# A two-layer adaptive transformer on one core: modulation made inside the stages, routing on logits, a fourth token buffer

## The edit

The setup stage is gone. Attention loads the small input and the columns' part of layer 0's modulation weights first, makes `silu` and four columns at once, and the other layer 0 vectors in a new step `rows`, put before the first `kT`. Layer 1's modulation is made in routing, and finished at the start of the expert stage. Routing searches the logits and takes the exponential of the 64 found. The expert stage has four token buffers in place of three, and TensorE waits for each gather by itself. The weights of attention are awaited in two groups, where each is used, and the last sequence's stores are issued from the step `h2`. The core of the diff:

```diff
 def attention_phase(nc, m):
     order = placed_order(ATTENTION_PLACE, ATTENTION_STEPS, attention_steps(), B)
+    order.insert(order.index(("kT", 0)), ("rows", 0))
...
             def _(sp):
+                def load_rows(b):
+                    for n, r in enumerate((ROW_GATE_A, ROW_SCALE_B, ROW_SHIFT_B)):
+                        sp.dma_start(rowb[:, b % 3, n, :], m.mod_rows[b:b + 1, r * C:(r + 1) * C].to_broadcast([P, C])).then_inc(rowb_loaded[b % 3], 16)
+
...
+                        if b >= 3:
+                            load_rows(b)
+                    if s[0] == "rows":
+                        sp.wait_ge(rows_final, 1)
+                        sp.dma_start(m.mod_rows[:, 0:4 * C], rows[:]).then_inc(rows_stored, 16)
+                        sp.wait_ge(rows_stored, 16)
+                        for b in range(3):
+                            load_rows(b)
...
-                    if s[0] == "h2T":
+                    if s[0] == ("h2T" if s[1] < B - 1 else "h2"):
...
+                sp.dma_start(cT[:], m.d["cT"]).then_inc(c_loaded, 16)
+                sp.dma_start(x_in[:, 0], m.d["x"][0:NT].rearrange("i p c -> p i c")).then_inc(in_loaded[0], 16)
+                sp.dma_start(wmod[:, :, 0:2 * C], m.d["wmod"][:, 0, :, 0:2 * C]).then_inc(mod_loaded[0], 16)
+                sp.dma_start(m.const[:, 0:C_NEGS], m.d["const"][:, 0:C_NEGS]).then_inc(const_loaded[0], 16)
+                for dst, name in early:
+                    sp.dma_start(dst[:], m.d[name]).then_inc(w_loaded[0], 16)
+                sp.dma_start(m.const[:, C_NEGS:C_END], m.d["const"][:, C_NEGS:C_END]).then_inc(const_loaded[1], 16)
+                sp.dma_start(wmod[:, :, 2 * C:6 * C], m.d["wmod"][:, 0, :, 2 * C:6 * C]).then_inc(mod_loaded[1], 16)
+                for dst, name in late:
+                    sp.dma_start(dst[:], m.d[name]).then_inc(w_loaded[1], 16)
...
+                    if s[0] == "rows":      # VectorE
+
+                        dve.wait_ge(const_loaded[0], 16)
+                        dve.wait_ge(const_loaded[1], 16)
...
+                        dve.wait_ge(row_fill, 1)
+                        dve.tensor_copy(rows[:], ps_row).then_inc(row_copy, 1)
...
+                    if s[0] == "rows":      # TensorE
+                        pe.wait_ge(mod_loaded[1], 16)
+                        for k in range(KC):
+                            for n in range(2):
+                                last = pe.matmul(ps_row[:, 2 * n * C:2 * (n + 1) * C], m.silu[:, 0, k, :],
+                                                 wmod[:, k, 2 * (n + 1) * C:2 * (n + 2) * C], start=k == 0, stop=k == KC - 1)
+                        last.then_inc(row_fill, 1)
...
-                pe.wait_ge(w_loaded, m.att_w_total)
+                pe.wait_ge(silu_ready, 1)
+                pe.wait_ge(mod_loaded[0], 16)
+                for j in range(4):
+                    for k in range(KC):
+                        last = pe.matmul(ps_col[:, j * B:(j + 1) * B], wmod[:, k, j * P:(j + 1) * P], m.silu[:, 0, k, :],
+                                         start=k == 0, stop=k == KC - 1)
+                last.then_inc(col_fill, 1)
+                pe.wait_ge(const_loaded[0], 16)
...
 def routing_phase(nc, m):
...
+                sp.dma_start(wmod[:], m.d["wmod"][:, 1]).then_inc(mod_loaded, 16)
...
+                first, last = m.att_sems[0].num, m.att_sems[-1].num
+                pool.sem_clear(range(first, last + 1))
...
-                dve.tensor_reduce(nmax[:], logits[:], AX_X, ALU.max, negate=True).then_inc(max_ready, 1)
-                dve.wait_ge(exp_ready, 1)
-                link(dve.reciprocal(total[:], total[:]))
-                link(dve.tensor_scalar(probs[:], probs[:], total[:, 0:1], None, ALU.mult))
                 for r in range(TOPK // 8):
                     part = slice(8 * r, 8 * r + 8)
-                    link(dve.max(out=vals[:, 0, part], in_=probs[:]))
...
+                    src = left if r else logits
+                    found = dve.max(out=top[:, part], in_=src[:])
...
+                    if r == 0:
+                        dve.tensor_scalar(nmax[:], top[:, 0:1], -1.0, None, ALU.mult).then_inc(max_ready, 1)
+                    if r == 1:
+                        dve.wait_ge(exp_ready, 1)
+                        link(dve.reciprocal(total[:], total[:]))
...
 def expert_phase(nc, m):
-    TOK, YS = 3, 2
+    TOK, YS = 4, 2
...
-        gathered = [sem(f"exp_tokens_gathered{s}") for s in range(TOK)]
+        gathered = [[sem(f"exp_tokens_gathered{s}_{i}") for i in range(4)] for s in range(TOK)]
...
-                    if k == 0 and tiles[0] == 0:
-                        pe.wait_ge(gathered[e % TOK], e // TOK * 64 + 64)
-                        if e:
-                            pe.wait_ge(t_act, e)
+                    if k == 0 and tiles[0] == 0 and e:
+                        pe.wait_ge(t_act, e)
...
                     for i in tiles:
+                        if k == 0:
+                            pe.wait_ge(gathered[e % TOK][i], e // TOK * 16 + 16)
...
+                gate(m.gate_row[:], rtmp[:, 0], rtmp[:, 1]).then_inc(row_final, 1)
+                for scale in (m.modT[:, 1, 2:4, :], m.modT[:, 1, 8:10, :]):
+                    link(dve.tensor_scalar(scale, scale, 1.0, None, ALU.add))
+                link(gate(m.modT[:, 1, 10:12, :], ctmp[:, 0], ctmp[:, 1]))
                 copy_tokens(0)
```

More of the change, by code:

```diff
@@ L34 @@
 HG = 4
-C_IDENT, C_NEGS, C_NEGT, C_KEEP, C_BD, C_SEQ, C_SGN, C_PARITY, C_ROPE = 0, 128, 256, 384, 512, 640, 641, 642, 644
-C_HEADS = C_ROPE + NT * 2 * HD
+C_IDENT, C_ROPE = 0, 128
+C_NEGS = C_ROPE + NT * 2 * HD
+C_NEGT, C_KEEP, C_BD, C_SEQ, C_SGN, C_PARITY, C_HEADS = (C_NEGS + n for n in (128, 256, 384, 512, 513, 514, 516))
 C_SPREAD = C_HEADS + KC * 32
@@ L70, in shape_constants @@
     c[:, C_PARITY + 1] = i // HD % 2 == 1
[L71 removed]
+    c[:, C_ROPE:C_NEGS] = rope_table().reshape(NT, P, 2 * HD).transpose(1, 0, 2).reshape(P, -1)
     for k in range(KC):
@@ L143, in index_of @@
     return {s: n for n, s in enumerate(steps)}, len(steps)
[L146 to L261, removed]
@@ L280, in sem @@
         def sem(name):
[L281 to L285, removed]
+            m.att_sems.append(ctx.enter_context(nc.semaphore(name)))
+            return m.att_sems[-1]
+        k6T = sb("k6T", [6 * HD + 3, 2, T], BF16)
+        v32 = sb("v32", [P, 2, NT, 32])
+        mhalf = sb("mhalf", [P, NT])
+        x_in = sb("x_in", [P, 3, NT, C])
+        wq = sb("wq_sb", [P, KC, C])
+        wkv = sb("wkv_sb", [P, KC, 3 * HD])
+        bq = sb("bq_sb", [P, KC])
+        bkv = sb("bkv_sb", [P, 3 * HD])
+        rope = sb("rope_sb", [P, 2, T])
+        wo = sb("wo_sb", [P, KC, C])
+        bo = sb("bo_sb", [P, C])
+        wg = sb("wg_sb", [P, KC, 32])
+        bg = sb("bg_sb", [P, 1])
+        early = ((wq, "wq"), (bq, "bq"), (wkv, "wkv"), (bkv, "bkv"), (rope, "rope"))
+        late = ((wo, "wo"), (bo, "bo"), (wg, "wg"), (bg, "bg"))
+        cT = sb("cT", [P, 2, KC, B])
+        wmod = sb("wmod", [P, KC, 6 * C])
+        eneg = sb("eneg", [P, 2, KC, B])
+        rows = sb("rows", [B, 4 * C])
+        rtmp = sb("rtmp", [B, 2, C])
+        ps_col = m.psum[:, 0, 0:4 * B]
+        ps_row = m.psum[0:B, 2:4, :].rearrange("b n f -> b (n f)")
+        c_loaded = sem("att_c_loaded")
+        mod_loaded = [sem(f"att_wmod_loaded{n}") for n in range(2)]
+        const_loaded = [sem(f"att_constants_loaded{n}") for n in range(2)]
+        w_loaded = [sem(f"att_weights_loaded{n}") for n in range(2)]
+        in_loaded = [sem(f"att_inputs_loaded{s}") for s in range(3)]
+        rowb_loaded = [sem(f"att_mod_rows_loaded{s}") for s in range(3)]
+        exp_done = sem("att_exp_done")
+        silu_ready = sem("att_silu_ready")
+        col_fill = sem("att_mod_cols_filled")
+        row_fill = sem("att_mod_rows_filled")
+        row_copy = sem("att_mod_rows_copied")
+        rows_final = sem("att_mod_rows_final")
+        rows_stored = sem("att_mod_rows_stored")
+        ready = sem("att_constants_ready")
         rowb = sb("rowb", [P, 3, 3, C])
@@ L363, in inputs, with mod_rows @@
         def inputs(b):
-            return in_loaded[b % 3], b // 3 * 64 + 64
+            return in_loaded[b % 3], b // 3 * 16 + 16
+        def mod_rows(b):
+            return rowb_loaded[b % 3], b // 3 * 48 + 48
         def last_use(b):
@@ L382, in step @@
                             sp.dma_start(x_in[:, b % 3], m.d["x"][b * NT:(b + 1) * NT].rearrange("i p c -> p i c")).then_inc(in_loaded[b % 3], 16)
-                        for n, r in enumerate((ROW_GATE_A, ROW_SCALE_B, ROW_SHIFT_B)):
-                            sp.dma_start(rowb[:, b % 3, n, :], m.mod_rows[b:b + 1, r * C:(r + 1) * C].to_broadcast([P, C])).then_inc(in_loaded[b % 3], 16)
+                        if b >= 3:
[6 more added lines that the diff above has]
+                            load_rows(b)
                     if s[0] == "qd":
@@ L442, in step @@
                         b = s[1]
+                        if b == 0:
```

(146 more changed lines are left out.)

20 lines of the change are left out of this document (11 added, 9 removed).

## What the kernel has to compute

```python
x = L0_attn_x                                                  # (8, 512, 256)
mod = (silu(L0_c) @ L0_wmod).reshape(8, 6, 1, -1)              # wmod (256, 1536)
sa, ca, ga, sb, cb, gb = (mod[:, n] for n in range(6))
ga = (2 * (ga >= 0) - 1) * maximum(abs(ga), 0.25)              # gb likewise
h = layernorm(x) * (1 + ca) + sa
x = x + ga * causal_attention(h)                               # 16 heads of 16, rope, one shared k and v
h = layernorm(x) * (1 + cb) + sb
x = x + gb * expert_choice_ffn(h)
...
mod = (silu(L1_c) @ L1_wmod).reshape(8, 6, 1, -1)              # the same six vectors
h = layernorm(x) * (1 + ca) + sa
x = x + ga * linear_attention(h)
h = layernorm(x) * (1 + cb) + sb
x = x + gb * coupling_ffn(h)

def expert_choice_ffn(x):                                      # 16 experts, 64 tokens each per sequence
    probs = softmax(x @ Wg + bg, over the tokens)
    vals, idx = top_k(probs of each expert, 64)
    tok = x[idx]
    h = relu(tok @ w1 + b1); h = relu(h @ w2 + b2); h = h @ w3 + b3
    return zeros.at[idx].add(h * vals)
```

## Where the time went without the edit

| | us |
|---|---|
| time, median of 3 runs | 1260.36 (1259.58 to 1262.72) |
| the profiled execution's own time | 1257.79 |
| its span | 1255.9 |
| TensorE busy | 1069.7 (85% of the span) |
| VectorE busy | 735.3 (59%) |
| ScalarE busy | 595.7 (47%) |
| GpSimd busy | 466.8 (37%) |

### One profiled run, no edit

How to read it: one execution, slowest core, us unless ns; L and a number is a source line. 1 busy time by engine, 2 the same in 40 slices (tenths; PEclk the granted TensorE clock), 3 DMA queues, 4 the chain that set the end, 5 groups by cost and what they waited for, 6 DMA issues and landing times. The chain is left out here.

```text
span 1255.9 us, 19876 instructions
## 1 busy us (share of the span) xinstructions
PE 1069.7 (85%) x6670; PEld 604.3 (48%) x6670; DVE 735.3 (59%) x1547; ACT 595.7 (47%) x1129; POOL 466.8 (37%) x692
## 2 busy tenths in 40 slices
PE   7369999999999998068898871899999992999997
PEld 5124445455454543035555540466666661455554
DVE  2166787787877783622322321677777762357756
ACT  0217676766767666012323221544444413867742
POOL 0246454463544511048887763433333201000000
PEclk8669999999999999579999995999999995999999
DMA  4044133351433311336666654011111004001101
GB/s 178 17 77 76 19 69 69 67 96 35 86 63 69 67 43 36 111 81 134 159 129 153 137 84 117 1 40 39 39 39 40 18 32 125 1 20 49 34 26 42
DMA packets 73124, 85.31 MB, mean 68 GB/s; under 512 B 12536, under 2 KB 67640, under 8 KB 72768
## 3 DMA queue, kind: packets, MB, share of 16 engines
q1 hardware_dynamic: 60736, 67.27, 20.9%
q0 software_dynamic: 12288, 16.79, 8.1%
HBM read 45.58 MB, written 25.47 MB: 57 GB/s over the span
## 5 line engine op out<-in xcount | busy, mean ns | idle before, releaser
L579 DVE TENSOR_REDUCE nmax<-psum 128x1 f32<-128x512 f32 (+3 forms) x352 | 215.4, 636 | 52.2 <-PE psum L771 46.7
L683 ACT ACTIVATE pT<-psum 128x512 f32<-128x512 f32 x320 | 181.1, 596 | 66.6 <-PE psum L790 36.6
L769 PE MATMUL psum<-k6T,q6T 96*128 96x512 bf16 (+3 forms) x512 | 128.3, 310 | 14.3 <-DVE nmax L579 10.0
L787 PE MATMUL psum<-q6T,k6T 99*128 99x512 bf16 x320 | 119.2, 382 | 1.1 <-ACT pT L683 0.9
L1008 POOL DMA_INDIRECT residual<-expert_y,idx_e x64 | 101.1, 1579 | 35.2 <-issue 17.6
L1404 DVE TENSOR_TENSOR l_scores<-psum,const_sb 128x512 f32<-128x512 f32 x128 | 79.4, 682 | 20.7 <-PE psum L1565 20.7
L771 PE MATMUL psum<-negs_bf,ident_bf 128*128 128x128 bf16 (+2 forms) x352 | 88.6, 252 | 0.0
L769 PEld LDWEIGHTS psum<-k6T,q6T 96*128 96x128 bf16 x512 | 45.8, 99 | 88.1 <-DVE nmax L579 55.1
L802 PE MATMUL psum<-pT,v 128*32 128x512 f32 x640 | 85.0, 604 | 0.0
L995 POOL DMA_INDIRECT expert_tokens<-router_input,idx_e x64 | 63.5, 993 | 54.3 <-POOLq L871 35.1
L1523 PE MATMUL psum<-l_hT,l_w 128*128 128x512 f32 x128 | 63.0, 615 | 0.8 <-ACT l_plus_one L1473 0.8
(11 more groups left out here) (262 smaller groups left out, 2246.1 us busy)
## 6 DMA issues: line engine op xcount, KB each, us to landing
q6T<-q_parts SPq DMA_DIRECT2D x96, 128.0 KB, 4.3
expert_w<-in_ew SPq DMA_DIRECT2D x16, 768.0 KB
x_in<-in_x SPq DMA_DIRECT2D x8, 512.0 KB, 4.0
residual<-x SPq DMA_DIRECT2D x32, 128.0 KB, 1.8
router_input<-h SPq DMA_DIRECT2D x32, 128.0 KB, 1.9
l_x<-residual SPq DMA_DIRECT2D x8, 512.0 KB, 4.2
x_dram<-l_x SPq DMA_DIRECT2D x32, 128.0 KB, 1.7
c_x<-x_dram SPq DMA_DIRECT2D x4, 1024.0 KB, 5.9
```

Of the source, the lines that this page charges most:

```text
L579: dve.tensor_reduce(nmax[:, i, u * nh:(u + 1) * nh], ps_s[:, n % SR, 0:nh * (i + 1) * P].rearrange("p (h k) -> p h k", h=nh), AX_X, ALU.ma ...
L683: act.activation(pT[:, n % PR].rearrange("p h t -> p (h t)"), ps_t[:, n % TR, :], ACT.Exp, scale=HD ** -0.5).then_inc(probs, 1)
L769: pe.matmul(out[:, a, :], q6T[0:6 * HD, b % 2, u * nh + a, i * P:(i + 1) * P], k6T[0:6 * HD, b % 2, 0:w], start=a == 0, stop=False, skip_g ...
L787: last = pe.matmul(out, k6T[:, b % 2, j * P:(j + 1) * P], q6T[:, b % 2, hg * 4:hg * 4 + 4, i * P:(i + 1) * P], start=True, stop=j < i)
```

## A guess before measuring

The prediction took one core's chain of stages as the bound, with GpSimd's queue pacing the experts. From 1260.4 us it took 29 (start), 2 (routing) and 12.4 (experts), giving 1217 us, range 1205 to 1231.

## Timing with the edit

The kernel now needs 3.5% less time.

The changed kernel takes 1218.15 us (median of 4 runs, 1216.56 to 1219.45) against 1260.41 us (median of 4 runs); the ratio is 0.9653, with a 95% interval of 0.9631 to 0.9674. The quotient of the two medians, 0.9665, lies within it. By the medians the gain is 42 us, and the time is near the 1217 us that were forecast.

What follows compares the result with a forecast made beforehand.

Steps and rivals of the forecast that it cites:

- the start: Setup and attention's start: 31.7 us go, 2.5 us taken back for SyncE's order, net 29 us less.
- The first transposes of attention: Start of attention: tokens land near 6 us, a 6.8 us chain from the statistics follows, transposes at 13 us, from 44.72.
- the price of the rows' store and loads in SyncE's order: Attention's ramp: store, landing and nine row loads ahead of the second sequence's tokens and Q's second half cost 2.5 us.
- Routing: Routing: first MAX8 starts when the logits land, 513.21 rather than 515.50; less a negation and a reciprocal, 2 us gained.
- The experts: Expert stage: GpSimd's queue sets the pace; fourth buffer moves one round of gathers into idle time; last scatter 744.5, gain 12.4 us.

## Afterwards

### Why the prediction was right, and where a step missed

The main cause of the 42 us is the start. With setup's work put back, and only the changes in routing and the experts kept, the kernel took 1245.61 us, a ratio of 0.9872 to the kernel before where the whole change has 0.9653: 27.6 us of the gain are the start. The rest lies in routing and the experts: 14 us by the traces, 16 by the ratio 0.9872.

The first transposes of attention were forecast at 13 us, after the tokens' landing and a 6.8 us chain from their statistics, for 44.72 before. They ran at 12.35. What held them before was setup's end on TensorE and the round trip of the rows, not the loads of weights, which had landed at 7.79 us. When setup made 4 of its 24 column blocks, with all loads and the round trip in place, the transposes ran at 34.30: 10.4 of the 32.4 us are the column blocks. The other 22 were not taken out in a run of their own. In the trace of that run they are the way of the rows: from the landing of the weights at 7.88 us, matmuls and VectorE's work to the store at 20.48, the store and the row loads to 27.52, and then the chain.

The step that missed is the price of the rows' store and loads in SyncE's order: I took 2.5 us for it, and mending the order won 5.3. The forecast named the wait for the tokens, but priced it at half of what it cost: it did not count how long the tokens travel among the transfers around them. The second sequence's tokens were issued at 42.23 us, and their statistics waited for them until 50.16, 7.9 us later, where such a load lands in 4.2 us at the median. The last of the nine row loads were still on their way, and six copies of Q's second half, which the same queue had held back, were issued right behind the tokens, from 42.71 us; they landed after 6.8 us at the median, where 4.6 is the median of all such copies. Between 46 and 50 us the DMA engines were full (share 1.10) while TensorE, VectorE and ScalarE did nothing. With the tokens loaded early and six of the nine loads moved behind the next Q, the statistics ran at 44.53 and the span ended 5.3 us earlier (1211.59 us, ratio 0.9623). The Trainium skill, in "DMA: Bandwidth & Descriptors", section "Issuing engines are not separate DMA queues", says that DMAs started by the scalar, the sync or the gpsimd engine all run on the same 16 DMA engines in the end and interleave there. The trace agrees for those of SyncE: 7.9 us for the tokens among the row loads and the copies of Q, against the median of 4.2.

A smaller loss was not in the sum: the head start fell by about 1 us at attention's end, from 28.8 us where ScalarE has the last logits to 27.8 where routing loads them. There SyncE's eight logits' stores run together from 477.52 us, since the last sequence's other stores now stand ahead of half of them. That was read from the trace and not tested.

Routing was forecast at 2 us less. From the issue of the logits' load to the first MAX8 (the instruction that finds eight maxima) it took 2.2 us less, and to the first gather 2.0. No run changed routing alone, and with setup's work put back the trace shows 0.5 us in place of the 2.0, as the logits came later behind the issue of their load (4.4 us to the search, 2.8 in the changed kernel).

The experts were forecast at 12.4 us less, because GpSimd's queue sets the pace and a fourth buffer moves one round of gathers into its idle time. From the first gather to the start of the last scatter the stage went from 217.4 to 205.6 us, 11.9 less. That it comes so near is partly luck, as two misses cancel. The first scatter, taken to stay 22.8 us behind the first gather, came after 24.4, 1.7 later; from there to the end of the last it took 182.7 us, 1.1 less than the forecast's 183.8 (560.67 to 744.5). The mechanism held: with three buffers again, and each gather still awaited by itself, the kernel took 1226.90 us (ratio 0.9717), and GpSimd was idle 8.07 us before the first scatters and 6.4 before the last two rounds. With four, all of GpSimd's waits for the experts' outputs were gone but 4.40 us before the first scatter. TensorE did not stop waiting for gathers, as the forecast had it: it waited 1.05 to 1.53 us for them at five later experts, without holding up GpSimd. And the forecast gave the whole gain to the buffer. In the traces 9.7 us are the buffer's, by the time 8. What single waits give is not clear of noise: 2.1 us with three buffers, 1.4 with four (206.9 us when all four gathers are awaited together, with no difference in the time, 0.9647 for 0.9653), while an unchanged expert stage took 222.3 us in place of 217.4 in the run with 4 column blocks.

That the total came so near is in part a matter of which runs are compared. The forecast's gains add up to 43.4 us. Between the two profiled executions, of 1257.79 and 1216.87 us, the gain in span is 40.9 us, 2.5 short of them; between the medians it is 42.3, and by the ratio 0.9653 it is 43.7. The head start at the logits' load was 27.8 us for 29 forecast: 32.3 at the first scores, less 4.8 at the second statistics, 1.3 regained by the last logits, and the 1 us at the end. Routing came out as forecast, the experts 0.5 short, and 0.8 went between the last scatter and the end of the span (41.7 to 40.9), which no run looked into.

### What to carry to other kernels

When a stage's only work before the first useful matmul is a small calculation, look for the few columns that the first consumer needs, and let the rest run in the ramp. When work is moved into an in-order DMA queue, count the bytes it puts ahead of the next needed load, and those that it pushes right behind it, and not only the time to issue it. Where an engine issues all of a stage's gathers and scatters back to back, one more buffer is worth, as here, what it fills of the idle time at both ends of the stage, and nothing per round.

### What the runs showed of the hardware

With 16 gathers queued ahead of the first scatter, the first scatter came 24.4, 24.8, 24.7 and 24.7 us after the first gather (the changed kernel, the one that awaits gathers together, the one with setup kept and the one with the row loads moved). With 12 it came after 22.8, 23.1 and 23.1 us (the kernel before, the changed kernel with three buffers, and the run with 4 column blocks). So the later first scatter goes with the fourth round of gathers, and not with awaiting each gather by itself, which the run with three buffers does too. In the changed kernel the transposes for the second expert were issued at 525.53 us and done by 526.35, but VectorE's copy of them began at 529.85, 1.7 us after the last of the 16 gathers ended (527.19 + 0.95 = 528.14). What holds it is open; the records name no engine or transfer of the kernel.

The order of SyncE also showed in TensorE's clock: from the first scores to 69.6 us its granted clock averaged 0.65 of 2.4 GHz in the changed kernel, with 7.02 us of standing still in it, and 0.79 with the tokens loaded early and six row loads moved. A full clock is 1.00 in these figures, and the lower level, 1.2 GHz, is 0.50.

Short waits of TensorE went with a lower clock too, but not each time. In the expert stage of the run with 4 column blocks three layers took 5.3 us in place of 3.60, at a mean clock of 0.68, right behind waits of 2.23, 2.14 and 2.42 us for a gather; a wait of 2.55 us in the same stage was followed by a layer of 3.60 us at 1.00. With three buffers it was three layers at 0.68, behind waits of 1.94, 2.00 and 1.15 us. In the kernel before, with waits up to 2.07 us, it was none. So these runs give no length of wait from which the clock falls.
